# A decoder of four layers on eight cores: softmax sums of 16 heads in one bank, a last mixer summed on TensorE, and VectorE's order of work redone

**Profiler page.** The page is one execution under the profiler, slowest core; times in us unless marked ns, Lnnn a source line. Parts: engine busy times, 40 slices in busy tenths (PEclk is TensorE's granted clock), DMA queues, the critical chain, the costliest instruction groups (busy, mean ns, idle before and its releaser), DMA issues.

```text
span 249.0 us, 4616 instructions; the slowest of 8 cores (243.2 to 249.0 us)
## 1 busy us (share of the span) xinstructions
PE 224.9 (90%) x1966; PEld 178.6 (72%) x1966; DVE 168.7 (68%) x348; ACT 68.4 (27%) x152; POOL 21.5 (9%) x37
## 2 busy tenths in 40 slices
PE   8799999999999997998859979989999997998695
PEld 6675567789778687976435957779999866953284
DVE  2517989889898889888995967352817388047711
ACT  2315256053212221722501012442112030601020
POOL 4003000000000000000003300000234000000000
PEclk9959999999999999999997999999999998579899
DMA  6999999899460000039000000700000000000000
GB/s 116 292 211 328 328 344 334 263 315 359 145 263 3 0 3 1 3 103 364 20 0 0 3 3 0 253 3 0 3 1 3 0 0 3 0 3 0 0 0 21
DMA packets 7769, 25.43 MB, mean 102 GB/s; under 512 B 1827, under 2 KB 5187, under 8 KB 6341
## 3 DMA queue, kind: packets, MB, share of 16 engines
q1 hardware_dynamic: 7750, 25.15, 32.1%
HBM read 25.02 MB, written 0.13 MB: 101 GB/s over the span
## 4 chain that ended last, share of the span: by engine, by line
PE 60%; DVE 28%; DMA 3%; ACT 3%; issue 2%; SPq 1%; POOL 1%; DVEq 0%; ACTq 0%
PE bank L278 58%; DMA w<-in_w0x 3%; DVE ng L1280 3%; DVE E L1637 2%; DVE o L1287 1%; SPq L1700 1%; DVE ng L1240 1%; POOL rstd L1645 1%; DVE mxraw L1338 1%; DVE mxraw L1328 1%; DVE h L1178 1%; PE bank L300 1%; DVE mxraw L1332 1%; DVE o L1511 1%; DVE mxw L1330 1%
## 5 line engine op out<-in xcount | busy, mean ns | idle before, releaser
L278 PE MATMUL bank<-identb 128*128 128x512 bf16 x111 | 30.0, 403 | 0.1
L1645 POOL TENSOR_TENSOR rstd<-ve,mhalf 128x1 f32<-128x1 f32 x12 | 6.6, 550 | 192.9 <-DVE ve L1173 192.9
L278 PE MATMUL bank<-hT,w 128*128 128x128 f32 x172 | 21.1, 279 | 1.7 <-ACT hT L939 1.3
L278 PEld LDWEIGHTS bank<-hT,w 128*128 128x128 f32 x172 | 19.8, 192 | 3.3 <-issue 2.0
L278 PEld LDWEIGHTS bank<-identb 128*128 128x128 bf16 x111 | 10.9, 103 | 12.3 <-issue 3.0
L939 ACT COPY hT<-bank 128x128 f32<-128x128 f32 x22 | 5.3, 268 | 51.3 <-PE bank L300 51.1
L278 PE MATMUL bank<-ident,mxraw 128*128 128x128 f32 x88 | 17.3, 278 | 1.3 <-DVE ng L1280 1.0
L278 PE MATMUL bank<-stepw,mxw 128*128 128x128 f32 x88 | 17.0, 275 | 0.0
L278 PE MATMUL bank<-nm,pick 128*128 128x128 f32 (+1 forms) x96 | 15.5, 310 | 0.4 <-DVE nm L1216 0.2
L278 PEld LDWEIGHTS bank<-ident,mxraw 128*128 128x128 f32 x88 | 13.7, 192 | 2.4 <-DVE ng L1280 1.3
L278 PEld LDWEIGHTS bank<-nm,pick 128*128 128x128 f32 x96 | 13.3, 213 | 2.0 <-DVE nm L1216 0.7
(11 more groups left out here) (273 smaller groups left out, 443.3 us busy)
## 6 DMA issues: line engine op xcount, KB each, us to landing
w2f<-in_w2f SPq DMA_DIRECT2D x1, 4104.0 KB, 19.1
mxraw<-in_mx SPq DMA_DIRECT2D x3, 1024.0 KB, 21.2
w0f<-in_w0f SPq DMA_DIRECT2D x3, 1024.0 KB, 16.8
w<-in_t SPq DMA_DIRECT2D x3, 768.0 KB, 6.3
w<-in_w SPq DMA_DIRECT2D x1, 2048.0 KB, 28.1
w0f<-in_w2f SPq DMA_DIRECT2D x1, 2048.0 KB, 8.6
mxraw<-in_ssm SPq DMA_DIRECT2D x1, 2048.0 KB, 11.6
w<-in_w SPq DMA_DIRECT2D x4, 256.0 KB, 5.4
```

The costliest lines, as they stand in the source:

```text
L278: return e.matmul(out, lhsT, rhs, start=start, stop=stop, skip_group_check=True)
L1645: e.tensor_tensor(rstd[:, :], ve[:, :], mhalf[:, :], ALU.pow).then_inc(*inc("rstd", L))
```

**Old kernel.**

| what | value |
|---|---|
| time, median of 3 runs | 248.99 us (248.61 to 251.87) |
| the profiled execution's own time | 250.78 us |
| its span, slowest core (7) | 249.0 us |
| spans of the eight cores | 243.2 to 249.0 us |
| their mean granted clocks | 0.952 (core 7) to 0.972 |
| PE, DVE, ACT, POOL busy | 90%, 68%, 27%, 9% |
| chain that ended last, by engine | PE 60%, DVE 28% |

**Computes.**

```python
x = x + L0_attn(_layernorm(x));  x = x + L0_xattn(...);  x = x + L0_ffn(...)
x = x + L1_attn(...)   # * 16 heads of 16, causal softmax
x = x + L1_xattn(...)  # * 16 heads, int8 fake-quantised q, o and weights
x = x + L1_ffn(...)    #   block-quantised (mx) weights and activations
x = x + L2_attn(...)   # * rotary, softmax
x = x + L2_xattn(...);  x = x + L2_ffn(...)
x = x + L3_attn(...)   # * 4 key heads for 16, window mask, softmax
x = x + L3_xattn(...)  # *
x = x + L3_ffn(...)    #   ternary weights

def attention(x):      # the starred softmax stages, in outline
    attn = jax.nn.softmax(scores, axis=-1)
    out = jnp.einsum('bhqk,bhkd->bhqd', attn, v)
    return out.transpose(0, 2, 1, 3).reshape(B, S, D) @ Wo.T

def L3_xattn(k, v, q, ssm_kernel, D, head_dim):   # head_dim 8
    ...
    out = y + kv * D[None, None, None, :, None]   # (b, i, j, h, l)
    out = jnp.einsum('bijhl,bhil->bjhl', out, q_) # multiply by q, sum over i
```

**Change tried.**

- The sums of all 16 heads go to one bank, 8 rows apart by head pairs (`ones8`); one reciprocal takes them, two matmuls with a 0/1 matrix (`wide8`) widen the result to the features, ScalarE copies the unnormalised values out, and VectorE multiplies.
- The last mixer's products are laid out so that TensorE adds the eight parts by accumulating eight identity matmuls; the two reductions on VectorE go.
- Block maxima and a weight's amax move into the time in which a norm waits for GpSimd; the keys' copy in L1 goes to ScalarE; the last ternary weight goes behind the maxima; the first wait in `mx_limit` moves one operation on.
- The numbers of fills change.

```diff
+        FILL_DOWN = {"L1": 1, "L1x": 1, "L2": 2, "L3": 2, "L3x": 6}
 
...
                 if L != "L1x":
-                    warm(psum[0], FILL_DOWN.get(L, 0))
+                    warm(psum[5], FILL_DOWN[L])
+                    widen(L)
...
                 n, mask = DEPTH[L], MASK.get(L)
                 w.wait_ge(*at("kT", L))
                 for k in range(2):
+                    if k and L == "L1x":
+                        seed("L1x", (7,))
+                        warm(psum[7], 3)
+                        seed("L1x", range(4, 7))
...
                 elif L == "L3":
+                    warm(bk, 2)
                     conv(3, (0, 1))
...
                 slots = vslotx if L == "L1x" else vslot
-                w.wait_ge(*at("ones16"))
+                w.wait_ge(*at("ones8"))
+                sums = take(0, "oT", L, 1)
                 for r in range(4):
                     a, b = r // 2, r % 2
-                    bk = take(2, "oT", L, 1) if r == 2 else psum[1 + a]
+                    bk = take(2, "oTc", L, 1) if r == 2 else psum[1 + a]
                     w.wait_ge(*at("exp", L, r))
-                    for k in range(2):
-                        for c in range(4):
-                            n_ = 4 * r + c
-                            lhsT = ones16[:, 32 * b:32 * b + 32] if k else slots[:, 32 * n_:32 * n_ + 32]
-                            i = mm(bk[32 * c:32 * c + 32, k * 128:k * 128 + 128], lhsT, E[:, n_ * 128:n_ * 128 + 128],
-                                   start=b + k == 0, stop=b == 1)
+                    for c in range(4):
+                        n_ = 4 * r + c
+                        i = mm(sums[32 * c:32 * c + 32, 0:128], ones8[:, 24 - 8 * r:56 - 8 * r], E[:, n_ * 128:n_ * 128 + 128],
+                               start=r == 0, stop=r == 3)
+                    if r == 3:
+                        i.then_inc(*inc("sums", L))
+                    for c in range(4):
+                        n_ = 4 * r + c
+                        i = mm(bk[32 * c:32 * c + 32, 0:128], slots[:, 32 * n_:32 * n_ + 32], E[:, n_ * 128:n_ * 128 + 128],
+                               start=b == 0, stop=b == 1)
                     if b:
                         i.then_inc(*inc("pv", L, a))
+
+            def widen(L):
+
+                w.wait_ge(*at("wide8"))
+                w.wait_ge(*at("rec", L))
+                for a in range(2):
+                    i = mm(psum[0][:, 128 * a + 128:128 * a + 256], wide8[:, 128 * a:128 * a + 128], rec8[:, :],
+                           start=a == 0, stop=True)
+                i.then_inc(*inc("widened", L))
...
                 mx_weight(5, range(2, 4))
-                seed("L1x")
+                seed("L1x", range(4))
                 scores("L1x", kTx)
                 softmax_values("L1x")
                 q8_weight(1)
+                warm(psum[6], 2)
+                widen("L1x")
                 mx_weight(7)
...
                     bk = take(5 + half, "gqT", half)
-                    warm(bk, 6)
+                    warm(bk, (8, 15)[half])
...
                 warm(psum[0], FILL_DOWN["L3x"])
-                w.wait_ge(*at("pd"))
                 for c in range(2):
-                    i = mm(bk[:, c * 128:c * 128 + 128], o[:, c * 128:c * 128 + 128], ident[:, :], stop=True)
+                    w.wait_ge(*at("pd", c, 1))
+                    for k in range(8):
+                        at_ = 1024 * c + 128 * k
+                        i = mm(bk[:, c * 128:c * 128 + 128], E[:, at_:at_ + 128], ident[:, :], stop=k == 7)
                 i.then_inc(*inc("down", "L3x"))
...
 
+            def values_copy(L):
+                for a in range(2):
+                    w.wait_ge(*at("pv", L, a))
+                    e.copy(o[:, a * 128:a * 128 + 128], psum[1 + a][:, 0:128]).then_inc(*inc("oTc", L, a))
+
             def exps(L):
                 for r in range(4):
                     w.wait_ge(*at("cols", L, r))
                     e.activation(E[:, r * 512:r * 512 + 512], psum[4 + r][:, :], ACT.Exp, scale=0.25).then_inc(*inc("exp", L, r))
...
+            w.wait_ge(*at("kz", "L1"))
+            e.copy(kT[:, 0:512], psum[2][:, :]).then_inc(*inc("kT", "L1", sem="kTa"))
...
                 e.tensor_scalar(ve[:, :], mv[:, 1:2], EPS, None, ALU.add).then_inc(*inc("var", L))
-                if L == "L0x":
-                    split_k(0)
+                if meanwhile:
+                    meanwhile()
...
             def normalise(L):
 
+                w.wait_ge(*at("sums", L))
+                e.reciprocal(rec8[:, :], psum[0][:, 0:128]).then_inc(*inc("rec", L))
+                w.wait_ge(*at("widened", L))
                 for a in range(2):
-                    w.wait_ge(*at("pv", L, a))
-                    e.reciprocal(o[:, a * 128:a * 128 + 128], psum[1 + a][:, 128:256]).then_inc(*inc("rec", L, a))
-                    w.wait_ge(*at("rec", L, a))
-                    e.tensor_tensor(oT[:, a, :], psum[1 + a][:, 0:128], o[:, a * 128:a * 128 + 128], ALU.mult
+                    w.wait_ge(*at("oTc", L, a))
+                    e.tensor_tensor(oT[:, a, :], o[:, a * 128:a * 128 + 128], psum[0][:, 128 * a + 128:128 * a + 256], ALU.mult
                                     ).then_inc(*inc("oT", L, a, sem="oTv"))
...
             def scale8(src, col, key, n=1):
+                amax8(src, col, key, n)
+                scales8(col, key, n)
+
+            def amax8(src, col, key, n=1):
                 e.tensor_reduce(q8s[:, col:col + n], src, AX, ALU.max, apply_absolute_value=True).then_inc(*inc("amax", *key))
+
+            def scales8(col, key, n=1):
                 w.wait_ge(*at("amax", *key))
                 e.tensor_scalar(q8s[:, col:col + n], q8s[:, col:col + n], 1.0 / 127.0, 1e-8, ALU.mult, ALU.max
...
                 a3 = a.unsqueeze(2).broadcast_to([128, nb, 32])
                 e.tensor_scalar(c.bitcast(I32), src.bitcast(I32), EXPONENT, None, ALU.bitwise_and).then_inc(*inc("mxu", *key, 0))
-                w.wait_ge(*at("mxu", *key, 0))
                 e.scalar_tensor_tensor(out=u3, in0=a3, scalar=top, in1=s3, op0=ALU.mult, op1=ALU.min
                                        ).then_inc(*inc("mxu", *key, 1))
+                w.wait_ge(*at("mxu", *key, 0))
                 e.tensor_tensor(c3, c3, a3, ALU.max).then_inc(*inc("mxu", *key, 2))
                 w.wait_ge(*at("mxu", *key, 1))
...
-                    l3x_products(e, c)
-                    w.wait_ge(*at("pq", c, 1))
-                    e.tensor_reduce(o[:, c * 128:c * 128 + 128].rearrange("p (h j) -> p h j", h=H), pd, AX, ALU.add
-                                    ).then_inc(*inc("pd"))
+                    y5 = y[:, :].rearrange("p (h c i j) -> p c h i j", c=2, i=8, j=8)
+                    pd = E[:, c * 1024:c * 1024 + 1024].rearrange("p (i h j) -> p h i j", i=8, h=H)
+                    qv = hT[:, c, :].rearrange("p (h i) -> p h i", h=H)
+                    w.wait_ge(*at("hT", "L3x", c))
+                    for half in range(2):
+                        t = slice(8 * half, 8 * half + 8)
+                        e.tensor_tensor(pd[:, t, :, :], y5[:, c, t, :, :], qv[:, t, :].unsqueeze(3).broadcast_to([128, 8, 8, 8]),
+                                        ALU.mult).then_inc(*inc("pd", c, half))
 
 
...
             e.tensor_tensor(x[:, :], x[:, :], psum[7][:, 0:256], ALU.add).then_inc(*inc("x", "L0"))
-            norm("L0x", x[:, :], "x", "L0")
...
             l0x_out()
-            norm("L0F", x[:, :], "x", "L0x")
...
             gate(0, ("silu0", 0), ("gate0", 0, 1), 5, 512, ("gated0", 0))
-            mx_block_maxima(1, range(4))
...
             mx_weight(4)
-            norm_sum("L1")
+            norm_sum("L1", meanwhile=lambda: mx_block_maxima(2, (0,)))
             for i in range(5, 7):
                 mx_weight(i)
-            k_copy("L1", 2)
-            mx_block_maxima(2, range(3))
             maxima("L1")
+            mx_block_maxima(2, (1,))
             max_lo("L1")
-            q8_weight_scale(0)
+            q8_weight_amax(0)
             q8_weight(0)
-            mx_block_maxima(2, (3,))
+            mx_block_maxima(2, (2, 3))
+            normalise("L1")
             mx_least(mxb[0][:, :], ("mxb", 2))
-            q8_weight_scale(1)
-            normalise("L1")
-            norm_sum("L1x")
+            norm_sum("L1x", meanwhile=lambda: q8_weight_amax(1))
             w.wait_ge(*at("norm", "L1x"))
             q8(h[:, :], "q")
...
             k_copy("L3", 2, 128)
             ternary(1)
-            ternary(2)
             maxima("L3")
             max_lo("L3")
...
             w.wait_ge(*at("zeros", "vslot"))
-            for b in range(2):
-                e.memset(ones16[:, 48 * b:48 * b + 16], 1.0).then_inc(*inc("ones16"))
...
             w.wait_ge(*at("load", "ident"))
+            for a in range(2):
+                first_ = ident[:, 16 * a:16 * a + 1]
+                e.tensor_copy(wide8[:, 128 * a:128 * a + 128].rearrange("p (c b d) -> p c b d", c=4, b=2),
```

(48 more changed lines are left out.)

**Outcome.** New time over old: 0.964, so faster.

The changed kernel takes 240.53 us, median of 10 runs, against 249.5 us before: ratio 0.964, interval 0.9594 to 0.9686. The profiled execution took 240.29 us; the spans of its cores are 235.9 to 238.5 us at clocks of 0.986 to 1.000, where they were 243.2 to 249.0 us at 0.952 to 0.972.

The account below looks back on a forecast made before the run. One chain of stages was taken as the bound, summed for core 7: 5 + 2.2 + 1.8 + 0.4 + 0.7 - 0.2 = 9.9 us. Of this 8.5 us came off 248.99, giving 240.5 us, between 237.0 and 244.5 us.

Parts of the forecast that it names:

- L3, 5 us forecast: L3's softmax stage: earlier maxima, a clock that stays up and fewer fills give 5.6 us, of which 5 us are counted.
- The earlier maxima: L3's softmax stage: with the ternary weight behind them, the maxima start about 0.8 us earlier and TensorE goes on without a pause.
- The clock, put at 3.3 us: L3: if the clock stays up, the 64 matmuls of values and sums and the 16 before them give back 3.3 us.
- Fewer fills ahead of the projection: L3, ahead of the output projection: two fills left of seven save some 1.5 us.
- One reciprocal instead of two: L1: one reciprocal of 0.95 us instead of two, with work moved into the norm's wait, saves another 0.7 us.
- a loss of 0.2 us: L2: loses 0.2 us, as its halves no longer overlap the sums and widening adds about 0.5 us.
- L1, 1.8 us forecast: L1: keys' copy on ScalarE saves 1.1 us; one reciprocal and work in the norm's wait save 0.7 us.
- L1x, 0.4 us of gain forecast: Stage L1x: gains 0.4 us; the prediction gives no further reason.
- The earlier norms: The norms of the earlier stages: a gain of 0.7 us.
- The last mixer, 2.2 us forecast: Last mixer: two reductions of 1.22 us go, first product starts 0.3 us earlier, sixteen matmuls add about 0.5; net 2.2 us.
- TensorE's sums, put at 0.5 us at the end: End of the last mixer: sixteen matmuls in place of four add about 0.5 us.
- The rival, that fewer fills lower the clock: L1, L2, L3x: clock falls, each softmax stage pays 3.3 us, about 10 us in all; time 250 us; no separate chance given.

**Why the time came out near the forecast, and which steps failed.**

The kernel went from 249.5 to 240.53 us, ratio 0.964 (0.9594 to 0.9686), and 240.5 us was forecast. The main cause is L3's softmax stage: VectorE did the second of two ternary weights ahead of the maxima, TensorE paused 1.37 us for them, and its granted clock fell to 0.64 on average for the rest of the stage on core 7. With that weight alone moved behind the maxima, in the kernel before, the stage took 20.05 or 20.06 us on every core where it had taken 25.49 us on the slowest and 24.68 us on average, and a run took 242.91 us.

- **L3, 5 us forecast: 5.42 us on the slowest core, the mechanism right, the terms not.** The earlier maxima, put at 0.8 us, gave 0.81 us: with the weight put back in the changed kernel, and the clock full, the stage was longer by that. The clock, put at 3.3 us from two groups of matmuls, gave 4.6 us: the order alone, in the kernel before, took 5.44 us off, 0.81 us of it by the maxima. Fewer fills ahead of the projection were put at 1.5 us, from fills that ended 2 us after VectorE; at the full clock they ended 1.20 us after it (215.20 against 214.00 us, with the order alone changed), and fills and all else that changed gave 1.07 us (20.05 against 18.98 us, with the old way of the sums in both). The new way of the sums takes 1.09 us again, which the forecast left out here. That over and under met is luck.
- **One reciprocal instead of two, counted as part of 0.7 us of gain in L1: wrong.** It costs. The changed kernel with the old sums takes 236.76 us: 0.98, 0.88, 0.66 and 1.09 us less in L1, L1x, L2 and L3. The step that failed was to count reciprocals by their number. In L2 and L3 the first of the old two ran beside TensorE's sums; the new one must wait for the last head, and behind it stand a widening and both products. In L3 that puts the last product at 4.71 us after the start of the sums instead of 3.62 us. The forecast saw the lost overlap only in L2, as part of a loss of 0.2 us; the stage lost 0.09 us as a whole, 0.66 us of it by the sums, hidden by other gains.
- **TensorE's own order was left out of the sum.** The widening is the next thing needed, but in L1 and L3 TensorE does bias and fills first. The Trainium skill, page "TensorE: Matmul & The Clock Gate", section "Step-by-step: what each phase is for", says that weight loads may be pulled ahead while matmuls keep the program's order. The trace agrees: 0.82 us from the end of the reciprocal to the widening in L3, 0.06 us once it stood first, and 0.66 and 0.49 us off L1 and L3.
- **L1, 1.8 us forecast: 0.76 us.** With the old sums it is 1.75 us (22.13 to 20.38 us), so the keys' copy on ScalarE, the work in the norm's wait and two fills fewer gave that together; no run takes them apart. The sums took 0.98 us of it.
- **L1x, 0.4 us of gain forecast: 0.64 us lost on the slowest core, 0.54 us on average.** VectorE got through reciprocal and products in 2.24 us instead of 2.46 us. But the widening, standing ahead of 16 matmuls of a later weight, held them back until the reciprocal was done, and they held back the transposes, which began 1.11 us after the products.
- **The earlier norms, 0.7 us: nothing in L0F,** which takes 15.70 us in both. A reduction in the norm's wait freed VectorE where TensorE's work ended the stage. The two stages ahead of it took 43.5 us on average in both kernels.
- **The last mixer, 2.2 us forecast: 1.37 us.** The reductions went as said. The term that was mis-sized is TensorE's sums, put at 0.5 us at the end, for sixteen matmuls in place of four; the trace counts thirty-two against four. They take 3.73 us, and being queued behind six fills they start 1.2 us after the first half's products are done. The products themselves, expected as long as before, are shorter.
- **The clock elsewhere, and a moved wait, not in the sum.** L1F gained 1.46 us on average and the last stage 0.70 us. Six fills in place of 8 and 15 brought the lower clock back in L1F on six of eight cores and cost 0.73 us over two stages. 0.52 us of L1F's gain isn't the clock's: a core that had kept the full clock there before took 20.75 us against 20.23 us; it fits the wait that moved one operation on in `mx_limit`, which VectorE does four times there (each second operation starts 0.12 us sooner), but this wasn't tried alone. The old mixer in the changed kernel brought the lower clock back behind the mixer and cost 0.7 to 1.1 us on six cores; yet the order in L3 alone, with the old mixer, had given 0.67 us there, and why is open. The rival, that fewer fills lower the clock, didn't come about: from L1 on all cores ran at a granted clock of 1.00.

So the total was near by errors that met, which is luck. On the slowest core 9.9 us were summed up, and its span fell by 10.5 us (249.0 to 238.5). Too much was claimed in L1, L1x, L0F and the mixer, 3.6 us together; missing were 2.5 us in L1F and the last stage, 0.4 us in L3, 0.1 us in L2, and 1.2 us by which the run up to L0F happened to be longer on the slowest core before (49.24 against 48.03 us). The forecast took 8.5 us of the 9.9 off, as cores at the higher clock gain less: the mean span fell by 8.6 us, the times by 9.0 us, from 249.5 and not from 248.99 us. Without the new sums the same change would have brought 3.6 us more by the spans.

**What to carry to other kernels.**

Read what an operation overlaps before counting it as saved: a half that runs beside another engine's work is cheaper than one operation over the whole that must wait for its end. Look for the pause of TensorE just before the granted clock falls, and ask which engine's filler work caused it; moving that one piece of work was worth more here (5.4 us in its stage) than the last mixer's new arithmetic (1.4 us), and the new sums cost time. A helper matmul that the chain waits for belongs ahead of fills and bias in TensorE's program, and nothing else that the chain needs soon should stand behind one that waits.

**What the runs showed of the hardware beyond the expected.**

- The clock fell after pauses of TensorE of 1.37 us in L3, 2.07 us behind the old mixer and 2.11 us in L1F, and held after pauses of 0.56 and 0.69 us at the same place in L3. The length of the pause alone doesn't decide it: two of eight cores kept the full clock after the pauses in L1F and behind the old mixer, and all eight kept it behind the old mixer, after 2.12 or 2.13 us, when only L3's order had been changed.
- In the last mixer the same 512 products per token and instruction took 684 ns in the new layout and 1064 ns in the old, in which the innermost step through one operand was eight elements. The Trainium skill, page "SBUF — State Buffer", section "Door 1: The DMA port swizzle", says that SBUF is read in lines of 16 bytes and that each step to a new line costs. The direction agrees; the layouts of the other operand and the result changed too, so the runs don't isolate it.
